# Attention scores in two rings of three PSUM banks, with maxima and exponentials over 1024 and 512 columns

## The chip, the cores and the metric

One core of a Trainium2 chip runs the whole program. The metric is the device time of one execution in microseconds (us). The engines are TensorE (PE in the profile, its weight loads PEld), VectorE (DVE), ScalarE (ACT), GpSimd (POOL) and SyncE (SP, which issues most DMAs); each works through its own list of instructions in order, and they meet at semaphores.

## The reference

The program is two transformer blocks on x of shape (16, 512, 128). The change touches the first attention alone: 16 heads of 8 columns, 512 positions, a softmax over blocks of 64 keys whose denominator is peculiar (`l` starts anew with every block, so the last block's sum alone remains, times `corr + 1`):

```python
def body(carry, kv):
    out, m, l = carry
    K_blk, V_blk = kv
    scores = jnp.einsum('bhqd,bhkd->bhqk', Q, K_blk) * SCALE
    M_ij = scores.max(axis=-1, keepdims=True)
    m_new = jnp.maximum(m, M_ij)
    corr = jnp.exp(m - m_new)
    exp_scores = jnp.exp(scores - m_new)
    chunk_sum = exp_scores.sum(axis=-1, keepdims=True)
    l_new = chunk_sum * corr + chunk_sum
    out_new = out * corr + jnp.einsum('bhqk,bhkd->bhqd', exp_scores, V_blk)
    return ((out_new, m_new, l_new), None)
(out, m, l), _ = jax.lax.scan(body, (out0, m0, l0), (Kb, Vb))
return out / l
...
x = x + _layernorm(_L0_attn_ref(_layernorm(x, axis=-1), ...), axis=-1)
```

A gated MLP, an attention made of Fourier transforms with a running sum, and a routed MLP follow. They stand in the kernel behind the part that is changed and are the same before and after.

## The kernel before

The block from line 452 on does the attention of all 16 batches. A *chunk* b is one batch; its 16 heads make four *groups* i = 0 to 3 of four heads, and `g = 4*b + i` counts all 64. `run_groups` (line 423) gives every engine the same list of steps, one for each group, written out for the first twelve and the last, and in a loop of four groups between. In one step an engine works on different groups: the scores `s` for the row maxima belong to group g, the transposed scores `T` and what follows from them to group g-2, so that the maxima are known when `T` is computed.

A group has 16 tiles n of `s` and 16 of `T`, four to a *quarter* q: n = 4q to 4q+3. Each is one matmul of 512 columns that fills one PSUM bank.

- **s** (`score_half`, L554): queries of one 128-row tile against all 512 keys, for one head. VectorE takes the maxima over blocks of 64 keys (`pair_reduce`, L810), two tiles in one instruction of 1024 columns.
- **T** (`score_T`, L567): keys of one tile against all 512 queries; the running maximum rides in as extra rows of the operands. ScalarE takes the exponential into `EX` (`exps`, L666), one tile of 512 columns in one instruction.
- **v** (`pv`, L577): values times exponentials for the four heads of one key tile `kt`, four heads in four column groups of the array, added up over the four key tiles in bank 6. `pv` of key tile q-1 stands in quarter q (that of the last tile in quarter 0 of the next step).
- **bank 7** (`bank7`, line 596): one small job at the end of each quarter: projections of a later chunk, the turning of maxima (L623), of outputs (L587), the output projection (L592). ScalarE empties the bank (`take`, L680), or VectorE does.

Before, the `s` tiles have PSUM banks 0 to 3, as two pairs in turn, and the `T` tiles banks 4 and 5. The order of the matmuls within a quarter is

```python
ORDER = "TssTvTssT"
```

and then bank 7. The two heads beside each other in `T s` and in `s T` lie in different halves of the array's rows. The waits that couple the engines are these:

```python
pe.wait_ge(pair_max, g * 8 + pair - 1)   # s: the pair two back has been reduced
pe.wait_ge(ex_set, g * 16 + n - 1)       # T n: the exponential of T n-2 is done
pe.wait_ge(ex_set, g * 16 + 4 * kt + 4)  # v: the four exponentials of its key tile
```

On ScalarE a step is 16 exponentials with the other work between: `take` of the last quarter's bank 7 after n = 0, `copy_out` (bank 6 to `OT`, L672) after n = 3, `take` of quarter 0 after n = 4, of quarter 1 after n = 8, `correction` after n = 9, `take` of quarter 2 after n = 12. On VectorE it is 8 pair reductions with other work between: `whole_max`, `low` (L826), the denominators and their inverses, `normalise`, parts of layer norms.

Of the kernel before, what the change touches and what calls it, by code (L numbers as in the profile page):

```python
# [58 lines left out]
def block_kernel(nc, io, out):  # L59
# [26 lines left out]
    with top:  # L86
# [243 lines left out]
        EX = sb("EX", [P, 2, HG, S], F32, p2)  # L330
# [37 lines left out]
        pair_done = sem("pair_done")  # L368
        pair_max = sem("pair_max")
# [74 lines left out]

        def head_T(n):

            return (n % HG) ^ 1

# [3 lines left out]
        with nc.Block() as block:  # L452
# [89 lines left out]
            def _(pe):  # L542
                pe.wait_ge(w3_in, 32)

                def score_half(b, i, g, n):

                    t, h = n // HG, n % HG
                    pair = n // 2
# [5 lines left out]
                    mm = pe.matmul(PS[:, 2 * (pair % 2) + n % 2, :], QR[rows, i, h // 2, t * P:(t + 1) * P],  # L554
                                   KR[rows, i, h // 2, :], start=True, stop=True)
                    if n % 2 == 1:
                        mm.then_inc(pair_done, 1)

                def score_T(j, g, n):
# [5 lines left out]
                    if some(g * 16 + n - 1):  # L565
                        pe.wait_ge(ex_set, g * 16 + n - 1)
                    pe.matmul(PS[:, 4 + n % 2, :], KR[rows, j, h // 2, kt * P:(kt + 1) * P], QR[rows, j, h // 2, :],  # L567
                              start=True, stop=True).then_inc(st_done, 1)

                def pv(j, g, kt):  # L570
                    pe.wait_ge(ex_set, g * 16 + 4 * kt + 4)
# [4 lines left out]
                    for h in range(HG):  # L576
                        mm = pe.matmul(PS[32 * h:32 * h + HD + 1, 6, :], VS[:, j, kt, h, :],  # L577
                                       EX[:, kt % 2, h, :], start=(kt == 0), stop=(kt == NT - 1))
# [58 lines left out]
                def step(b, i, g, has):  # L637
                    for q in range(NT):
# [3 lines left out]
                        for what in ORDER:  # L642
                            if what == "s":
                                if has(0):
                                    score_half(b, i, g, n_half)
# [13 lines left out]
            def _(act):  # L659
                def exps(g, n):  # L660
                    act.wait_ge(st_done, g * 16 + n + 1)
                    kt, h = n // HG, head_T(n)

                    if n % HG == 0 and some(g * 4 + kt - 1):
                        act.wait_ge(pv_done, g * 4 + kt - 1)
                    act.activation(EX[:, kt % 2, h, :], PS[:, 4 + n % 2, :], ACT.Exp,  # L666
# [46 lines left out]
                def step(b, i, g, has):  # L713
                    for n in range(NT * HG):
                        if has(2):
                            exps(g - 2, n)
                        if n == 0 and not (isinstance(g, int) and g == 0):
                            take(*behind(b, i, 1), g - 1, 3)
                        if n == 3 and has(3):
                            copy_out(g - 3)  # L720
                        if n == 4:
                            take(b, i, g, 0)
                        if n == 8:
                            take(b, i, g, 1)
                        if n == 9 and has(1):
                            correction((i - 1) % NG, g - 1)
                        if n == 12:
# [4 lines left out]
            def _(pool):  # L732
# [12 lines left out]
                def maxima(i, g):  # L745
# [8 lines left out]
                    whole = m_all[:].rearrange("q (p a t) -> q a p t", a=2, t=NT)  # L754
# [47 lines left out]
            def _(dve):  # L802
                dve.wait_ge(w3_in, 32)

                def pair_reduce(i, g, u):

                    t, v = u // 2, u % 2
                    dve.wait_ge(pair_done, g * 8 + u + 1)
                    rows = bmax[:, i % 2].rearrange("p (h t) b -> p h t b", t=NT)
                    dve.tensor_reduce(rows[:, 2 * v:2 * v + 2, t, :],  # L810
                                      PS[:, 2 * (u % 2):2 * (u % 2) + 2, :].rearrange("p h (b k) -> p h b k", k=BLK),
                                      AX_X, ALU.max).then_inc(pair_max, 1)

                def previous_max(i, g):
                    dve.wait_ge(pair_max, g * 8 + 8)
# [15 lines left out]
                def denominators(b, i, g):  # L831
# [4 lines left out]
                    sums = OTT[:].rearrange("p (k d) -> p k d", d=32)[:, :, HD].rearrange("p (t h) -> p h t", t=NT)  # L836
# [1152 lines left out]
```

## Time and profile before

| | us |
|---|---|
| time, median of 3 runs | 1869.55 (1843.13 to 1870.49) |
| the profiled execution | 1841.4 |
| its span, first to last instruction | 1839.5 |
| PE busy over the span | 1624.9 (88%) |
| DVE busy | 1309.1 (71%) |
| ACT busy | 1157.1 (63%) |
| POOL busy | 675.7 (37%) |

The profiled execution is a run of its own, a little under the lowest of the three timed ones. Its instruction records start and end on one clock, so a difference of two starts on one engine is what a piece of work took there, waits included. A matmul's end is modelled; its start is recorded. The attention takes the part from about 60 us to about 905 us of the span.

### The profile page before, as it was taken

The numbers are of one execution on the slowest core, as the hardware profiler recorded it, in microseconds if no ns is written. First come the engines' busy times: TensorE is split into PE (matmuls) and PEld (weight loads), VectorE is DVE, ScalarE is ACT, GpSimd is POOL, SyncE is SP. The second block draws the span as 40 slices with busy tenths as digits, with TensorE's granted clock in tenths as the row PEclk, the third lists the DMA queues.
The fourth block names the chain that finished last, engine by engine and source line by source line (L and its number), as shares of the span: only waits on it lengthen the run. The fifth ranks groups of instructions, "written<-read, shape, count | busy, mean of one in ns | idle before, by whom it ended". The sixth has DMA issues, their size and how long they took to land. (4 is left out here: it accounts for less than half of the span.)

```text
span 1839.5 us, 34502 instructions
## 1 busy us (share of the span) xinstructions
PE 1624.9 (88%) x8576; PEld 910.1 (49%) x8577; DVE 1309.1 (71%) x3101; ACT 1157.1 (63%) x2266; POOL 675.7 (37%) x983
## 2 busy tenths in 40 slices
PE   1899999999999999999869999999679883699996
PEld 1333444343343444333347777777545553466664
DVE  2999988888888888888146666666536763366665
ACT  1487888888888888888546666666426654244432
POOL 2224332333333323222233333333324776244444
PEclk8799999999999999999679999999889985799999
DMA  4333323222222232221020000000030112222220
GB/s 111 74 107 89 90 79 92 72 84 81 82 81 81 76 92 83 63 68 34 6 70 1 1 1 0 0 0 1 1 96 10 49 46 73 85 61 58 58 58 17
DMA packets 84444, 102.46 MB, mean 56 GB/s; under 512 B 15995, under 2 KB 49537, under 8 KB 84368
## 3 DMA queue, kind: packets, MB, share of 16 engines
q1 hardware_dynamic: 78992, 88.89, 17.5%
q0 software_dynamic: 5376, 12.66, 1.9%
q8 instruction: 35, 0.57, 0.1%
q14 instruction: 41, 0.34, 0.1%
HBM read 61.44 MB, written 35.33 MB: 53 GB/s over the span
## 5 line engine op out<-in xcount | busy, mean ns | idle before, releaser
L666 ACT ACTIVATE EX<-PS 128x512 f32<-128x512 f32 x1024 | 588.0, 600 | 160.5 <-PE PS L567 138.2
L810 DVE TENSOR_REDUCE bmax<-PS 128x16 f32<-128x1024 f32 x512 | 619.1, 1215 | 97.3 <-PE PS L554 95.0
L567 PE MATMUL PS<-QR,KR 35*128 35x512 f32 x1024 | 442.4, 481 | 12.7 <-ACT EX L666 12.7
L554 PE MATMUL PS<-KR,QR 33*128 33x512 f32 x1024 | 368.2, 457 | 24.5 <-DMA KR<-k_scr 19.0
L567 PEld LDWEIGHTS PS<-QR,KR 35*128 35x128 f32 x1024 | 178.7, 186 | 351.9 <-ACT EX L666 311.8
L577 PE MATMUL PS<-EX,VS 128*9 128x512 f32 x2048 | 273.2, 606 | 1.8 <-ACT EX L666 1.2
L752 POOL TENSOR_TENSOR m_diff<-m_prev,m_all 128x16 f32<-128x16 f32 x64 | 14.3, 223 | 414.9 <-DVE m_all L822 414.9
L554 PEld LDWEIGHTS PS<-KR,QR 33*128 33x128 f32 x1024 | 144.9, 189 | 32.9 <-issue 20.7
L1016 PE MATMUL PS<-pA,wb 128*128 128x512 f32 x640 | 157.1, 401 | 0.0
L1016 PEld LDWEIGHTS PS<-pA,wb 128*128 128x128 f32 x640 | 120.4, 191 | 27.5
L1845 ACT ACTIVATE g<-PS 128x512 f32<-128x512 f32 x72 | 43.0, 597 | 142.0 <-PE PS L1805 142.0
L1162 ACT ACTIVATE gelud<-PS,scales 128x512 f32<-128x512 f32 x128 | 88.3, 690 | 61.5 <-PE PS L1016 58.2
L1016 PE MATMUL PS<-pB,wb 128*128 128x512 f32 x512 | 120.7, 395 | 0.0
L1116 POOL CAST pA<-gated 128x512 fp32r<-128x512 f32 x64 | 57.3, 895 | 169.9 <-DVE gated L1216 169.6
L1016 PEld LDWEIGHTS PS<-pB,wb 128*128 128x128 f32 x512 | 96.1, 188 | 23.4
L1016 PE MATMUL PS<-pX,wb 128*128 128x512 f32 x256 | 77.0, 443 | 19.7 <-DVE gated L1216 17.3
L1859 POOL TENSOR_TENSOR rs<-ve,neg_half 128x1 f32<-128x1 f32 x72 | 40.8, 567 | 132.2 <-DVE ve L1900 132.2
L1216 DVE SCALAR_TENSOR_TENSOR gated<-PS,scales,sil 128x512 f32<-128x512 f32 x64 | 47.2, 747 | 50.2 <-ACT sil L1142 41.6
L1865 POOL DMA_INDIRECT out<-o,idx x72 | 74.4, 1033 | 17.3 <-issue 17.3
L1804 PE MATMUL PS<-sgu,xT 128*128 128x512 f32 x144 | 77.8, 622 | 0.2 <-issue 0.2
L1142 ACT ACTIVATE sil<-PS,scales 128x512 f32<-128x512 f32 x64 | 43.1, 687 | 52.0 <-PE PS L1016 48.9
L1805 PE MATMUL PS<-wgu,xT 128*128 x144 | 74.2, 597 | 0.0
(226 smaller groups left out, 2789.4 us busy)
## 6 DMA issues: line engine op xcount, KB each, us to landing
QR<-q_scr SPq DMA_DIRECT2D x256, 64.0 KB, 2.4
KR<-k_scr SPq DMA_DIRECT2D x256, 64.0 KB, 2.4
k_scr<-partsB SPq DMA_DIRECT2D x42, 256.0 KB, 2.9
rows<-row_scr SPq DMA_DIRECT2D x72, 129.0 KB, 2.1
q_scr<-partsB SPq DMA_DIRECT2D x28, 256.0 KB, 3.0
X<-in_L_attn_x SPq DMA_DIRECT2D x16, 256.0 KB, 3.0
X<-x SPq DMA_DIRECT2D x16, 256.0 KB, 2.4
xB<-in_L_attn_x SPq DMA_DIRECT2D x14, 256.0 KB, 3.4
```

The costliest lines, as they stand in the source:

```text
L554: mm = pe.matmul(PS[:, 2 * (pair % 2) + n % 2, :], QR[rows, i, h // 2, t * P:(t + 1) * P], KR[rows, i, h // 2, :], start=True, stop=True)
L567: pe.matmul(PS[:, 4 + n % 2, :], KR[rows, j, h // 2, kt * P:(kt + 1) * P], QR[rows, j, h // 2, :], start=True, stop=True).then_inc(st_done, 1)
L577: mm = pe.matmul(PS[32 * h:32 * h + HD + 1, 6, :], VS[:, j, kt, h, :], EX[:, kt % 2, h, :], start=(kt == 0), stop=(kt == NT - 1))
L666: act.activation(EX[:, kt % 2, h, :], PS[:, 4 + n % 2, :], ACT.Exp, scale=SCALE).then_inc(ex_set, 1)
L810: dve.tensor_reduce(rows[:, 2 * v:2 * v + 2, t, :], PS[:, 2 * (u % 2):2 * (u % 2) + 2, :].rearrange("p h (b k) -> p h b k", k=BLK), AX_X, ...
L1016: mm = pe.matmul(bank, lhs, rhs, start=(n == 0), stop=(n == len(todo) - 1))
L1116: pool.tensor_copy(pA[:, s, f, 0, :], gated[:, n % HR, :]).then_inc(hi0_set, 1)
L1162: act.activation(gelud[:, f, :], PS[:, f, :], ACT.Gelu, scale=scales[:, 2 + layer, f:f + 1]).then_inc(gelu_set, 1)
L1216: dve.scalar_tensor_tensor(gated[:, n % HR, :], PS[:, 2 * (n % 2) + 1, :], scales[:, 1, n % FB:n % FB + 1], sil[:, n % 2, :], ALU.mult, AL ...
L1804: pe.matmul(PS[:, 2 + 2 * s, :], xT7[:, s, 0, :], sgu[:], start=True, stop=True)
L1805: pe.matmul(PS[:, 3 + 2 * s, :], xT7[:, s, 1, :], wgu[:, ds(e * (2 * F1), 2 * F1)], start=True, stop=True).then_inc(gu7_done, 1)
L1865: pool.indirect_dma_start(out=out_rows, out_offset=bass.IndirectOffsetOnAxis(idx7[:, k:k + 1], 0), in_=o7[:, k % 4, :], in_offset=None, bo ...
```

## The change

The six score banks are shared out anew: `s` has banks 0 to 2 and `T` banks 3 to 5, each a ring in which tile n follows tile n-3. The tiles of a ring are read in *units*: two tiles in neighbouring banks (1024 columns), then one (512), so that 16 tiles make 11 units: (0,1), (2), (3,4), (5), (6,7), (8), (9,10), (11), (12,13), (14), (15). One reduction on VectorE and one exponential on ScalarE is made for each unit. `EX` loses its key-tile axis, since a unit can reach over two key tiles. `bank_of` moves the ring by one bank in odd groups. The order of the maxima in memory becomes that of the tiles, and the lines that read them follow. On ScalarE, `take` of the last quarter moves ahead of the first exponential, `copy_out` behind the first unit, and the other jobs behind the units that end at n = 2, 7, 8 and 11. `ORDER` stays as it was.

```diff
+        def bank_of(i, n):
+            return (n + i % 2) % RING3
+        def unit_of(n):
+            return 2 * (n // RING3) + (n % RING3 == RING3 - 1)
+        UNITS = unit_of(TG - 1) + 1
+        def tiles_of(u):
+            return [n for n in range(TG) if unit_of(n) == u]
+        def units_before(i, g, n):
+            if n >= RING3:
+                return g * UNITS + unit_of(n - RING3) + 1
+            last = max(k for k in range(TG) if bank_of(i + 1, k) == bank_of(i, n))
+            return (g - 1) * UNITS + unit_of(last) + 1 if some(g) else 0
...
-                    if n % 2 == 0 and some(g * 8 + pair - 1):
-                        pe.wait_ge(pair_max, g * 8 + pair - 1)
+                    if some(units_before(i, g, n)):
+                        pe.wait_ge(unit_max, units_before(i, g, n))
...
-                    if some(g * 16 + n - 1):
-                        pe.wait_ge(ex_set, g * 16 + n - 1)
+                    if some(units_before(j, g, n)):
+                        pe.wait_ge(ex_set, units_before(j, g, n))
...
-                    pe.wait_ge(ex_set, g * 16 + 4 * kt + 4)
+                    pe.wait_ge(ex_set, g * UNITS + unit_of(HG * kt + HG - 1) + 1)
...
-                def exps(g, n):
-                    act.wait_ge(st_done, g * 16 + n + 1)
-                    kt, h = n // HG, head_T(n)
+                def exps(j, g, u):
+                    ns = tiles_of(u)
+                    kt, slot, bank = ns[-1] // HG, ns[0] % (2 * HG), RING3 + bank_of(j, ns[0])
+                    act.wait_ge(st_done, g * TG + ns[-1] + 1)
...
-                    act.activation(EX[:, kt % 2, h, :], PS[:, 4 + n % 2, :], ACT.Exp,
+                    act.activation(EX[:, slot:slot + len(ns), :], PS[:, bank:bank + len(ns), :], ACT.Exp,
...
-                    for n in range(NT * HG):
+                    if not (isinstance(g, int) and g == 0):
+                        take(*behind(b, i, 1), g - 1, 3)
+                    for u in range(UNITS):
                         if has(2):
-                            exps(g - 2, n)
-                        if n == 0 and not (isinstance(g, int) and g == 0):
-                            take(*behind(b, i, 1), g - 1, 3)
-                        if n == 3 and has(3):
+                            exps((i - 2) % NG, g - 2, u)
+                        n = tiles_of(u)[-1]
+                        if n == 1 and has(3):
                             copy_out(g - 3)
-                        if n == 4:
+                        if n == 2:
                             take(b, i, g, 0)
...
+                def unit_reduce(i, g, u):
+                    ns = tiles_of(u)
+                    bank = bank_of(i, ns[0])
+                    dve.wait_ge(unit_done, g * UNITS + u + 1)
+                    dve.tensor_reduce(bmax[:, i % 2, ns[0]:ns[-1] + 1, :],
+                                      PS[:, bank:bank + len(ns), :].rearrange("p h (b k) -> p h b k", k=BLK),
+                                      AX_X, ALU.max).then_inc(unit_max, 1)
```

ScalarE, one step of the attention and the start of the next, before: exponentials are `EX<-PS`, `OTT` is the `take` of quarter 2, `OT` is `copy_out`, `xTB` the `take` of quarter 0, `m_row` that of quarter 1.

```order
L704 COPY OTT<-PS 128x512
L666 ACTIVATE EX<-PS 128x512 x7
L672 COPY OT<-PS 128x512
L666 ACTIVATE EX<-PS 128x512
L688 COPY xTB<-PS 128x512
L666 ACTIVATE EX<-PS 128x512 x4
L699 COPY m_row<-PS 32x128
L666 ACTIVATE EX<-PS 128x512
```

ScalarE at the same place now:

```order
L727 COPY OTT<-PS 128x512
L689 ACTIVATE EX<-PS 128x1024
L689 ACTIVATE EX<-PS 128x512 x2
L689 ACTIVATE EX<-PS 128x1024
L695 COPY OT<-PS 128x512
L689 ACTIVATE EX<-PS 128x512
L711 COPY xTB<-PS 128x512
L689 ACTIVATE EX<-PS 128x1024
L689 ACTIVATE EX<-PS 128x512
L689 ACTIVATE EX<-PS 128x1024
L722 COPY m_row<-PS 32x128
L689 ACTIVATE EX<-PS 128x512
```

The `take` of quarter 0 (`xTB`) stood behind the exponential of tile 4 and now stands ahead of the unit that holds tiles 3 and 4; the `take` of quarter 1 stood behind tile 8 and now stands ahead of it.

TensorE, from the bank 7 job at the end of quarter 0 to the `v` of quarter 1, before, with the semaphores that each waits for:

```order
L618 MATMUL PS<-xTB,wk 128x512 [waits use_read]
L567 MATMUL PS<-QR,KR 128x512 [waits ex_set]
L554 MATMUL PS<-KR,QR 128x512 [waits pair_max]
L554 MATMUL PS<-KR,QR 128x512
L567 MATMUL PS<-QR,KR 128x512 [waits ex_set]
L577 MATMUL PS<-EX,VS 9x512 [waits ot_set,vs_set,ex_set]
L577 MATMUL PS<-EX,VS 9x512 x3
```

TensorE at the same place now:

```order
L640 MATMUL PS<-xTB,wk 128x512 [waits use_read]
L589 MATMUL PS<-QR,KR 128x512 [waits ex_set]
L576 MATMUL PS<-KR,QR 128x512 [waits unit_max] x2
L589 MATMUL PS<-QR,KR 128x512 [waits ex_set]
L599 MATMUL PS<-EX,VS 9x512 [waits ot_set,vs_set,ex_set]
L599 MATMUL PS<-EX,VS 9x512 x3
```

The matmuls stand where they stood; each `s` has a wait of its own, and the count of `ex_set` for which the `v` of quarter 1 waits now includes the unit of tiles 3 and 4, whose tile 4 is the first `T` of that same quarter.

## Rows read from the trace of the kernel before

**Rows 1.** Busy time of each engine, 200 to 400 us (window, length, engines, PEclk, DMA, GB/s)

```profile
200.00:400.00 200.00, 195.70 (x1181) 80.55 (x1177) 177.09 (x309) 166.04 (x330) 71.69 (x140) 1.00 0.29 82
```

**Rows 2.** The page's costliest groups: exponentials and maxima (busy, mean ns, idle before)

```profile
L666 ACT ACTIVATE EX<-PS 128x512 f32<-128x512 f32 x1024 | 588.0, 600 | 160.5 <-PE PS L567 138.2
L810 DVE TENSOR_REDUCE bmax<-PS 128x16 f32<-128x1024 f32 x512 | 619.1, 1215 | 97.3 <-PE PS L554 95.0
```

**Rows 3.** Who waited for whom over the span (total us, times, longest)

```profile
PEld PS L567 <- ACT EX L666: 311.8, 551, 1.7
```

**Rows 4.** Timeline of PE, 501 to 516 us (start, length, engine, line, count)

```profile
501.87 1.12 PE L618 MATMUL PS<-xTB,wk 128*128 128x512 f32 x2
502.93 0.49 PE L567 MATMUL PS<-QR,KR 35*128 35x512 f32 x1
...
505.71 0.27 PE L623 MATMUL PS<-idf,m_part 128*32 128x128 f32 x1
505.91 0.49 PE L567 MATMUL PS<-QR,KR 35*128 35x512 f32 x1
...
509.09 0.50 PE L567 MATMUL PS<-QR,KR 35*128 35x512 f32 x1
...
509.44 0.40 PE L567 MATMUL PS<-QR,KR 35*128 35x512 f32 x1
...
509.76 1.04 PE L577 MATMUL PS<-EX,VS 128*9 128x512 f32 x8
510.74 0.50 PE L567 MATMUL PS<-QR,KR 35*128 35x512 f32 x1
510.74 0.73 PE L554 MATMUL PS<-KR,QR 33*128 33x512 f32 x2
511.34 0.49 PE L567 MATMUL PS<-QR,KR 35*128 35x512 f32 x1
511.76 0.66 PE L587 MATMUL PS<-idf,AOs 128*128 128x128 f32 x4
512.35 0.50 PE L567 MATMUL PS<-QR,KR 35*128 35x512 f32 x1
...
515.02 1.16 PE L592 MATMUL PS<-wv,xTB 128*128 128x128 f32 x8
516.11 0.50 PE L567 MATMUL PS<-QR,KR 35*128 35x512 f32 x1
```

**Rows 5.** Timeline of ACT, 509 to 512 us

```profile
509.71 0.60 ACT L666 ACTIVATE EX<-PS 128x512 f32<-128x512 f32 x1 [0.42 <-PE PS L567]
510.20 0.58 ACT L704 COPY OTT<-PS 128x512 f32<-128x512 f32 x1
...
510.67 0.62 ACT L666 ACTIVATE EX<-PS 128x512 f32<-128x512 f32 x1
...
511.28 0.60 ACT L666 ACTIVATE EX<-PS 128x512 f32<-128x512 f32 x1
```

**Rows 6.** Timeline of DVE, around 505 and 511 us

```profile
504.83 0.68 DVE L826 TENSOR_TENSOR partsB<-PS,partsB 128x512 fp32r<-128x512 f32 x1
...
511.51 1.23 DVE L810 TENSOR_REDUCE bmax<-PS 128x16 f32<-128x1024 f32 x1 [0.42 <-PE PS L554]
```

**Rows 7.** Line 278: the one ScalarE instruction of 1024 columns (min/median/max ns)

```profile
L278 ACT CAST parts<-PS x2: 1012/1012/1012, 22.1 to 26.5; 128x1024 fp32r<-128x1024 f32 x2
```

**Rows 8.** Timeline of PE: the turning of the maxima four groups after that at 505.71

```profile
558.03 0.27 PE L623 MATMUL PS<-idf,m_part 128*32 128x128 f32 x1
```

**Rows 9.** PE's timeline and the windows where the granted clock (third from the end) falls

```profile
877.57 1.28 PE L567 MATMUL PS<-QR,KR 35*128 35x512 f32 x2 [0.25 <-ACT EX L666]
...
875.00:878.00 3.00, 2.75 (x13) 0.83 (x12) 1.40 (x6) 2.65 (x6) 0.63 (x3) 1.00 0.00 0
878.00:881.40 3.40, 3.40 (x13) 0.77 (x12) 0.00 (x0) 1.48 (x4) 0.00 (x0) 0.51 0.00 0
...
983.77 3.65 PE L1016 MATMUL PS<-pX,wb 128*128 128x512 f32 x8 [1.84 <-DVE gated L1216]
...
983.90:987.30 3.40, 3.40 (x9) 2.55 (x10) 2.42 (x4) 1.38 (x2) 2.26 (x3) 0.50 0.00 0
```

More of the change, by code:

```diff
@@ L367, in block_kernel @@
         vs_set = sem("vs_set")
-        pair_done = sem("pair_done")
-        pair_max = sem("pair_max")
+        unit_done = sem("unit_done")
+        unit_max = sem("unit_max")
         st_done = sem("st_done")
@@ L543, in _, with score @@
                 pe.wait_ge(w3_in, 32)
-                def score_half(b, i, g, n):
+                def score(b, i, g, n):
                     t, h = n // HG, n % HG
-                    pair = n // 2
                     if n == 0:
                         pe.wait_ge(load_in[i], (b + 1) * (PART_LOADS * 16))
-                    if n % 2 == 0 and some(g * 8 + pair - 1):
-                        pe.wait_ge(pair_max, g * 8 + pair - 1)
+                    if some(units_before(i, g, n)):
+                        pe.wait_ge(unit_max, units_before(i, g, n))
                     rows = slice(HALF * (h % 2), HALF * (h % 2) + SROWS)
-                    mm = pe.matmul(PS[:, 2 * (pair % 2) + n % 2, :], QR[rows, i, h // 2, t * P:(t + 1) * P],
+                    mm = pe.matmul(PS[:, bank_of(i, n), :], QR[rows, i, h // 2, t * P:(t + 1) * P],
                                    KR[rows, i, h // 2, :], start=True, stop=True)
-                    if n % 2 == 1:
-                        mm.then_inc(pair_done, 1)
+                    if n == tiles_of(unit_of(n))[-1]:
+                        mm.then_inc(unit_done, 1)
                 def score_T(j, g, n):
@@ L577, in pv @@
                         mm = pe.matmul(PS[32 * h:32 * h + HD + 1, 6, :], VS[:, j, kt, h, :],
-                                       EX[:, kt % 2, h, :], start=(kt == 0), stop=(kt == NT - 1))
+                                       EX[:, kt % 2 * HG + head_T(h), :], start=(kt == 0), stop=(kt == NT - 1))
                     mm.then_inc(pv_done, 1)
@@ L659, in _ @@
             def _(act):
-                def exps(g, n):
-                    act.wait_ge(st_done, g * 16 + n + 1)
-                    kt, h = n // HG, head_T(n)
-                    if n % HG == 0 and some(g * 4 + kt - 1):
+                def exps(j, g, u):
+                    ns = tiles_of(u)
+                    kt, slot, bank = ns[-1] // HG, ns[0] % (2 * HG), RING3 + bank_of(j, ns[0])
+                    act.wait_ge(st_done, g * TG + ns[-1] + 1)
+                    if any(n % HG == 0 for n in ns) and some(g * 4 + kt - 1):
                         act.wait_ge(pv_done, g * 4 + kt - 1)
-                    act.activation(EX[:, kt % 2, h, :], PS[:, 4 + n % 2, :], ACT.Exp,
+                    act.activation(EX[:, slot:slot + len(ns), :], PS[:, bank:bank + len(ns), :], ACT.Exp,
                                    scale=SCALE).then_inc(ex_set, 1)
@@ L803, in _ @@
                 dve.wait_ge(w3_in, 32)
[L805 to L812, printed above, removed]
+                def unit_reduce(i, g, u):
[5 more added lines that the diff above has]
+                                      AX_X, ALU.max).then_inc(unit_max, 1)
                 def previous_max(i, g):
-                    dve.wait_ge(pair_max, g * 8 + 8)
+                    dve.wait_ge(unit_max, (g + 1) * UNITS)
                     if some(g):
@@ L878, in step @@
                     behind2 = i == 2 and exists(b - 2)
-                    for u in range(8):
+                    for unit in range(UNITS):
                         if has(0):
-                            pair_reduce(i, g, u)
+                            unit_reduce(i, g, unit)
+                        u = {0: 0, 1: 1, 3: 2, 4: 3}.get(unit)
                         if u == 2 and i >= 2 and exists(b + 2):
```

23 lines of the change are left out of this document (12 added, 11 removed).

## The prediction

> **What bounds the kernel now.** I read the busy time by stretches first, then the waits, then the timelines of the three engines side by side. In the attention PE is shown busy 195.7 of 200 us at the full clock, DVE 177.1 and ACT 166.0 [rows 1]; matmul ends are modelled, so this does not prove that PE never waits. The waits say that it does: the weight load of a T waited 551 times for an exponential, 311.8 us in all [rows 3], part of it behind a matmul still running. So the question belongs to the timeline, where starts are recorded.
>
> A group of before takes 13.08 us: the maxima are turned at 505.71 [rows 4] and again, four groups on, at 558.03 [rows 8]; 52.32 / 4. What would PE need without waits? Its blocks, start to start [rows 4]: T s s T takes 0.67 (509.09 to 509.76), 0.35 for the first pair and 0.32 for the second; v takes 0.98 (509.76 to 510.74). Bank 7 takes 0.20 for the maxima (505.71 to 505.91), 0.59 for a turning (511.76 to 512.35), 1.06 for a key or query projection (501.87 to 502.93) and 1.09 for a value or output projection (515.02 to 516.11). Over a chunk's four groups the jobs are: quarter 0 value, turning, query, key, 0.95 on average; quarter 1 maxima, 0.20; quarter 2 a turning, 0.59; quarter 3 project, nothing, two turnings, 0.57. So a group needs 4 x (0.67 + 0.98 + 0.67) + 2.31 = 11.6 us and loses 1.5 us to waits.
>
> One such wait: the T at 511.34 starts 0.60 after its neighbour at 510.74 instead of 0.33, because it shares its bank with the tile whose exponential ran from 510.67 to 511.29 [rows 4, 5]. That exponential was late because the take of bank 7 stood ahead of it (510.20). The ring of two banks and ScalarE's order bind together; DVE, at 88%, is close.
>
> **The links for the new schedule.** From a T's start to its exponential: 0.62 where the T follows bank 7 (509.09 to 509.71), 0.54 where it follows v (510.74 to 511.28). From an exponential's end to the T that waits for it: 0.05 (511.29 to 511.34). Copy start to next start: 0.47 (510.20 to 510.67) [rows 4, 5]. An exponential of 512 columns takes 0.60 [rows 2]. One of 1024 is not shown. Upper bound: two of them, 1.20. Lower: 0.60, as if width were free. Nearest row: the cast of 1024 columns takes 1.012 [rows 7], a copy of 512 takes 0.58 [rows 5], so 512 columns more cost 0.43; I take 1.03. A reduction of 1024 takes 1.23, starting 0.04 after the second s ends (510.74 + 0.73 = 511.47, to 511.51). One of 512 lies between zero and 1.23; VectorE's other operation on one bank takes 0.68 [rows 6] and I take 0.69. From a reduction's end to an s waiting for it I take 0.05, as for T; it could be zero or, as from PE to ACT, 0.62 less the 0.50 of the matmul, 0.12.
>
> **The change part by part.** *Fewer, wider instructions.* ScalarE's 16 exponentials become 11, five of them wide. Neighbours on ScalarE overlap by about 0.1 (509.71 + 0.60 against 510.20), so each merge saves about 0.06, 0.3 us a group. DVE goes the other way: 8 reductions become 11, about 0.07 more each, 0.2 us a group. Neither is on PE's path by itself, so I count both at zero; the waits below contain what they do to PE.
>
> *The waits.* I lay the new list on the links, with zero at the start of T4, the first T of quarter 1. ScalarE's place in the order is as the order shows: take of quarter 0 before the unit (3,4).
>
> Quarter 1. The unit (3,4) needs T4, so its exponential starts at 0.62 (the take, from about 0.11, is out of the way at 0.58) and ends at 1.65. The v of this quarter needs tile 3, which lies in that unit: v starts at 1.70, not at 0.67. This is a new wait of 1.03 us in every group, and everything behind it on PE, which is all its work, moves. Then T6 at 2.68, T7 and s7 at 3.02, maxima, T8 at 3.55.
>
> Quarter 2. T9 needs the bank of T6, so the unit (6,7): 3.02 + 0.54 + 1.03 + 0.05 = 4.64. Its neighbour s9 needs the maxima of (6,7): s7 ends at 3.42, the reduction runs from 3.46 to 4.69, s9 at 4.74; it stands ahead of T9. Without waits both would start at 3.88, so 0.86 more. T10 at 6.05, bank 7 at 6.72, T12 could start at 7.31. It needs the unit (9,10): 6.05 + 0.54 + 1.03 + 0.05 = 7.67; s12, behind it, needs the maxima of (9,10): 6.05 + 0.50 + 0.04 + 1.23 + 0.05 = 7.87. So 0.36 and 0.20 more.
>
> Quarter 3. T13 at 8.20, v at 8.53 (its unit (11) is ready), T14 at 9.51, T15 at 9.84 (its unit (12,13) is just ready), bank 7 at 10.17. Next T0 at 10.74 plus, in the one group of four without a job there, 0.5 for the exponential of T14, 0.13 on average: 10.87.
>
> Quarter 0. The ring shifts at a group's edge, and in every second group s1 needs the last unit's maxima, which VectorE reaches after (14): T1 about 0.5 after T0 instead of 0.33, 11.37. v 11.70, T2 12.68, T3 13.02, or 13.10 with the maxima of (0,1) behind it, bank 7 at 13.43, 0.95 on average, next T4 at 14.38.
>
> The moved jobs of ScalarE hide in this: `copy_out` stands behind the unit (0,1), which ends at 11.37 + 0.54 + 1.03 = 12.94, when the v that it copies is done, and the unit (2) behind it ends near 13.9, before T5 asks for its bank. The row of maxima is copied out in quarter 1 as before; SP loads it for the T0 of the next step, most of a group later, so SP's queue and POOL's steps are not on the path.
>
> So a group takes 14.38 for 13.08: 1.30 us more. The waits of before at the end of quarters are gone in this sum, which starts from 11.6 and adds 2.8 of new ones. The two first steps have no T and the two last no s; I count 60 groups, 78 us. The other stages keep their code, and I give them no change.
>
> The profiled run took 1841.4 (span 1839.5): 1919. The median of the runs shown lies 28 above it: 1948. Of the four times known two are near 1842 and two near 1870, so the next median can land by either; I say 1940.
>
> **The rivals.**
> *R1, the clock falls too.* For it: where s falls away and PE waits 0.25 at 877.57, the granted clock goes from 1.00 (2.4 GHz) to 0.51 in the next stretch (1.2 GHz is 0.50), and in the MLP, 1.84 us without a matmul before 983.77 is followed by 3.4 us at 0.50 [rows 9]. The new list has waits of 1.03 and 0.86 within 3 us. Against it: before, with its 1.5 us of waits a group, holds 1.00 [rows 1]. Such a stretch costs at most half its length, 1.7 us: one fall in each group is 109 us more, one in each chunk 27; with one in every two groups, 54 on 1940: 1994.
> The Trainium skill, page "TensorE: Matmul & The Clock Gate", section "A second HAM failure mode: psum-queue depth-cycling", says that short idles between groups of matmuls, from cycling through PSUM banks, can make the clock swing between its levels. By that rule R1 would be likelier than I make it; the 1.00 of [rows 1], where banks are cycled as well, does not bear the rule out for waits as short as before's, and no run yet shows the longer ones.
> *R2, only the large waits are real.* The waits at T12, s12, T1, T0 and T3 (0.36, 0.20, 0.17, 0.13, 0.08: 0.9) have thin margins. If links are some tenths shorter than I take them, these go, and 1.30 becomes 0.4: 24 us, 1870 + 24 = 1894. It decides where the exponential of (9,10) ends within 0.7 of T11.
> *R3, faster.* The ring of three does all it could: no T waits, and a group takes 11.6. That is 1.48 x 60 = 89 us less, 1781. It is decided at one place: the exponential of (3,4) would have to be done 0.67 after T4 begins. With the lower bound of 0.60 for 1024 columns v still starts at 0.62 + 0.60 + 0.05 = 1.27, so even the bound speaks against it; it needs the wait to be satisfied earlier than the list says.
> With that lower bound alone the 1.30 becomes 0.87, 52 us; from the profiled run, 1893.
>
> **How the numbers follow.** Forecast 0.66, R1 0.17, R2 0.13, R3 0.04. About 2% (37 us) is what a measurement of this kernel can tell from no change. The forecast and R1 are slower by more than that: 0.83. R2 is within: 0.13. R3 is faster: 0.04. The range takes the forecast with its low bound (1893, and a little for the links below 0.05) and R1 at one fall in two groups with some spread: 1885 to 2010.
>
> **What would show it.** Right: the timeline of PE shows a gap of about 1 us ahead of the first v in a group (L599), ended by an exponential of 1024 columns, and a second ahead of the ninth s or T; groups of 14.2 to 14.6 us between maxima; wide exponentials near 1.03 us; DVE near 82% and ACT near 73% of a stretch. Wrong: groups under 13 us, or v starting within 0.7 of T4. R1 is right if windows in the attention show a clock under 1.00.

## The result and the profile after

The changed kernel takes 2124.14 us (median of 10 runs, 2106.3 to 2270.88) where the kernel before takes 1847.32 on the same chip (10 runs). Six of the ten lie between 2106 and 2125 and four between 2186 and 2271, with a lower granted clock over the run (0.74 to 0.78 for 0.82 to 0.83); by the faster runs of both kernels the ratio is 1.1447, 95% interval 1.1379 to 1.1514, and where times are compared below, 2117, the median of those six, stands for the changed kernel. The prediction was 1940 us, 1885 to 2010. The profiled execution took 2215.56 us at a mean clock of 0.77, more than the median; so I read lengths at each level of the clock from it, and not the sum.

First where the time lies. The rows are those of the T, with their first and last start, after and then before.

```profile
L589 PE MATMUL PS<-QR,KR x1024: 386/625/794, 71.5 to 1277.6; 35*128 35x512 f32 x171
```

```profile
L567 PE MATMUL PS<-QR,KR x1024: 386/494/793, 65.3 to 905.3; 35*128 35x512 f32 x171
```

The stretch of the T grew from 840.0 to 1206.1 us, by 366.1; the spans differ by 374.1. So nearly all of it lies in the attention; of the other 8.0 us 6.2 lie ahead of the first T, and the stages behind the attention gave next to nothing, as forecast. The median T is shown 625 ns long where it was 494, and that is the matmul itself and not a wait ahead of it. The busy times by windows say what it is (window, length, PE, PEld, DVE, ACT, POOL, granted clock, DMA share, GB/s):

```profile
200.00:400.00 200.00, 188.75 (x728) 65.44 (x729) 117.75 (x225) 98.91 (x154) 43.37 (x87) 0.54 0.20 55
...
464.00:511.00 47.00, 40.33 (x247) 15.97 (x243) 37.19 (x77) 32.17 (x53) 17.71 (x35) 1.00 0.24 70
512.00:528.00 16.00, 15.73 (x61) 4.98 (x57) 8.59 (x13) 7.40 (x13) 0.00 (x0) 0.50 0.17 48
...
529.00:607.00 78.00, 66.43 (x413) 27.10 (x413) 62.34 (x124) 53.65 (x87) 23.98 (x49) 1.00 0.26 74
...
612.00:950.00 338.00, 322.35 (x1171) 108.38 (x1163) 181.15 (x341) 162.01 (x251) 67.22 (x132) 0.50 0.17 49
...
1021.00:1160.00 139.00, 118.71 (x724) 47.00 (x722) 111.40 (x215) 95.32 (x155) 38.08 (x77) 1.00 0.23 68
```

Against [rows 1], the same 200 us hold 728 matmuls instead of 1181, at a clock of 0.54 instead of 1.00. The column of PE's busy time misleads here: at 0.50 (1.2 GHz) PE is shown busy 95% of the time, at 1.00 (2.4 GHz) only 85%, because each matmul takes longer. One stretch of the loop runs at 1.00 from 529 to 607 us, the next at 0.50 for at least 338 us without a break. Nothing in the program differs between them: it is the same loop. The clock comes back without any change in the program, too: a stretch at 0.50 from 512 to 528 us has the loop at 1.00 on either side of it, and from 1021 to 1160 us the loop runs at 1.00 once more. Four groups of it at either level, from one turning of the maxima to the one four groups on ([rows 4, 8] have the like of before):

```profile
534.16 0.28 PE L645 MATMUL PS<-idf,m_part 128*32 128x128 f32 x1
...
593.61 0.28 PE L645 MATMUL PS<-idf,m_part 128*32 128x128 f32 x1
...
653.57 0.40 PE L645 MATMUL PS<-idf,m_part 128*32 128x128 f32 x1
...
742.58 0.40 PE L645 MATMUL PS<-idf,m_part 128*32 128x128 f32 x1
```

At 1.00 a group takes 59.45 / 4 = 14.86 us, at 0.50 it takes 89.01 / 4 = 22.25; in the loop before it was 13.08, at 1.00. So two things happened: waits of 1.78 us a group, and a clock at which the group takes 7.4 us more again. In this execution the first is 1.78 x 63 = 112 us, and the other 254 of the 366 are put down to the clock.

One group at full clock shows the waits that the prediction walked through. PE, from T4 of a group (545.65) to T4 of the next (560.54):

```profile
545.65 0.49 PE L589 MATMUL PS<-QR,KR 35*128 35x512 f32 x1
...
545.99 0.40 PE L589 MATMUL PS<-QR,KR 35*128 35x512 f32 x1
547.32 1.05 PE L599 MATMUL PS<-EX,VS 128*9 128x512 f32 x8 [0.93 <-ACT EX L689]
...
549.19 0.50 PE L589 MATMUL PS<-QR,KR 35*128 35x512 f32 x1
549.19 0.50 PE L576 MATMUL PS<-KR,QR 33*128 33x512 f32 x1
550.35 0.49 PE L576 MATMUL PS<-KR,QR 33*128 33x512 f32 x1 [0.66 <-DVE bmax L834]
...
553.45 0.50 PE L589 MATMUL PS<-QR,KR 35*128 35x512 f32 x1 [0.28 <-ACT EX L689]
553.68 0.50 PE L576 MATMUL PS<-KR,QR 33*128 33x512 f32 x2
...
556.60 0.47 PE L589 MATMUL PS<-QR,KR 35*128 35x512 f32 x1 [0.49 <-ACT EX L689]
...
557.24 0.50 PE L589 MATMUL PS<-QR,KR 35*128 35x512 f32 x1
...
559.06 0.50 PE L589 MATMUL PS<-QR,KR 35*128 35x512 f32 x1
559.48 1.12 PE L638 MATMUL PS<-xTB,wq 128*128 128x512 f32 x2
560.54 0.49 PE L589 MATMUL PS<-QR,KR 35*128 35x512 f32 x1
```

The v starts 1.67 after T4 (547.32), behind the wide exponential from 546.24 (its row takes in the one of 512 columns behind it). The s of n = 9, which the prediction calls the ninth, starts 1.16 after T8 (549.19 to 550.35), behind the reduction of 1024 columns from 549.07; T12 and s12 start 0.23 apart (553.45 and 553.68). T0 of the next step waits 0.49 (556.60). The timelines of ACT and of DVE:

```profile
546.24 1.52 ACT L689 ACTIVATE EX<-PS 128x1024 f32<-128x1024 f32 x2
549.11 1.02 ACT L689 ACTIVATE EX<-PS 128x1024 f32<-128x1024 f32 x1 [1.35 <-PE PS L589]
```

```profile
549.07 1.22 DVE L834 TENSOR_REDUCE bmax<-PS 128x16 f32<-128x1024 f32 x1 [0.48 <-PE PS L576]
...
550.41 0.68 DVE L834 TENSOR_REDUCE bmax<-PS 128x8 f32<-128x512 f32 x1
```

The engines themselves did about what was said of them: the page's groups of maxima and exponentials, against [rows 2], show ACT 52 us less busy (0.8 a group, forecast 0.3) and DVE 18 more (0.3, forecast 0.2), and from 529 to 607 us DVE is busy 80% and ACT 69%, forecast 82 and 73.

```profile
L834 DVE TENSOR_REDUCE bmax<-PS 128x8 f32<-128x512 f32 (+1 forms) x704 | 637.5, 929 | 443.2 <-PE PS L576 442.1
L689 ACT ACTIVATE EX<-PS 128x512 f32<-128x512 f32 (+1 forms) x704 | 536.2, 791 | 440.2 <-PE PS L589 418.1
```

In the sum of waits over the span the T's wait of [rows 3] is 214.3 us, down from 311.8, and two others stand beside it, v's and s's:

```profile
PEld PS L589 <- ACT EX L689: 214.3, 216, 1.7
...
PEld PS L599 <- ACT EX L689: 98.9, 99, 1.7
PEld PS L576 <- DVE bmax L834: 95.1, 142, 2.3
```

Now to the clock. One fall of it can be seen from close by. It comes at 607 us, right behind a v's wait of 0.93; the T after it is shown 0.79 long, those at 1.00 0.40 to 0.50. Such a wait, 0.93 to 1.03, stands in each group since 529 us (0.93 at 547.32 too), so it does not say why the clock fell here and not a group earlier:

```profile
605.45 0.40 PE L589 MATMUL PS<-QR,KR 35*128 35x512 f32 x1
606.77 1.42 PE L599 MATMUL PS<-EX,VS 128*9 128x512 f32 x8 [0.93 <-ACT EX L689]
608.13 0.79 PE L589 MATMUL PS<-QR,KR 35*128 35x512 f32 x1
```

### The profile page after: what moved, and what is told of

The parts are those of the page before. It is cut to its first block and busy times, and to the rows that moved or that the text cites. A ratio compares the mean times of both kernels' runs of the same rounds, so it can differ in the third digit from the quotient of the medians.

```text
span 2213.6 us, 34099 instructions
## 1 busy us (share of the span) xinstructions
PE 1927.4 (87%) x8576; PEld 964.0 (44%) x8577; DVE 1337.5 (60%) x3293; ACT 1133.8 (51%) x1946; POOL 676.2 (31%) x983
## 5 line engine op out<-in xcount | busy, mean ns | idle before, releaser
L834 DVE TENSOR_REDUCE bmax<-PS 128x8 f32<-128x512 f32 (+1 forms) x704 | 637.5, 929 | 443.2 <-PE PS L576 442.1
L689 ACT ACTIVATE EX<-PS 128x512 f32<-128x512 f32 (+1 forms) x704 | 536.2, 791 | 440.2 <-PE PS L589 418.1
L576 PE MATMUL PS<-KR,QR 33*128 33x512 f32 x1024 | 541.8, 619 | 58.9 <-DVE bmax L834 39.4
L589 PE MATMUL PS<-QR,KR 35*128 35x512 f32 x1024 | 552.8, 613 | 16.7 <-ACT EX L689 16.6
L599 PE MATMUL PS<-EX,VS 128*9 128x512 f32 x2048 | 397.5, 861 | 47.6 <-ACT EX L689 47.5
L589 PEld LDWEIGHTS PS<-QR,KR 35*128 35x128 f32 x1024 | 222.5, 253 | 456.8 <-issue 237.0
L576 PEld LDWEIGHTS PS<-KR,QR 33*128 33x128 f32 x1024 | 217.3, 254 | 115.9 <-DVE bmax L834 95.1
L599 PEld LDWEIGHTS PS<-EX,VS 128*9 128x9 f32 x2048 | 31.6, 92 | 171.1 <-ACT EX L689 98.9
```

The lines of the kernel that those rows point to most:

```text
L576: mm = pe.matmul(PS[:, bank_of(i, n), :], QR[rows, i, h // 2, t * P:(t + 1) * P], KR[rows, i, h // 2, :], start=True, stop=True)
L589: pe.matmul(PS[:, RING3 + bank_of(j, n), :], KR[rows, j, h // 2, kt * P:(kt + 1) * P], QR[rows, j, h // 2, :], start=True, stop=True).then ...
L689: act.activation(EX[:, slot:slot + len(ns), :], PS[:, bank:bank + len(ns), :], ACT.Exp, scale=SCALE).then_inc(ex_set, 1)
L834: dve.tensor_reduce(bmax[:, i % 2, ns[0]:ns[-1] + 1, :], PS[:, bank:bank + len(ns), :].rearrange("p h (b k) -> p h b k", k=BLK), AX_X, ALU ...
```

## The experiments

Theory A, in all of them: the change costs twice, the length of its waits at full clock, and the clock, which these waits let fall and which then stays low for many groups. What stands against it is named in each expectation. A group's length is the mean, from T0 to T0, over the groups of the loop that ran wholly at the clock named.

**Work in the waits (fill_both).** If the clock falls because PE stands still, then PE with more to do is faster. The kernel after, with matmuls of v's shape, whose results are overwritten or never read, in the two longest waits, four and three (each is shown as two in the profile). The waits for bank 6 and for the values move ahead of the filling, since it needs them:

```diff
+def fill_v(j):
+    for h in range(HG):
+        pe.matmul(PS[32 * h:32 * h + HD + 1, 6, :], VS[:, j, 0, h, :], EX[:, h % 2, :],
+                  start=True, stop=True)
...
-    pe.wait_ge(ex_set, g * UNITS + unit_of(HG * kt + HG - 1) + 1)
+    if kt == 0 and some(g):
+        pe.wait_ge(ot_set, g)
     if kt == 0:
         pe.wait_ge(vs_set, g + 1)
-    if kt == 0 and some(g):
-        pe.wait_ge(ot_set, g)
+        fill_v(j)
+    pe.wait_ge(ex_set, g * UNITS + unit_of(HG * kt + HG - 1) + 1)
...
+def fill_s(j):
+    for h in range(1, HG):
+        pe.matmul(PS[32 * h:32 * h + HD + 1, 7, :], VS[:, j, 0, h, :], EX[:, 4, :],
+                  start=True, stop=True)
...
+if q == 2 and n_half == 9 and has(1) and has(2):
+    fill_s((i - 2) % NG)
```

> The changed kernel with work put into its two longest waits on TensorE: four matmuls of the shape of v into bank 6 ahead of the v of quarter 1, three of that shape into the free partitions of bank 7 between the two s of quarter 2's first block (their results are overwritten or unused). Theory A (the waits let the granted clock fall, and once at 1.2 GHz it stays there for many groups): with PE busy in the waits the clock holds 1.00, groups take 14.8 to 15.2 us everywhere, time 1940 to 1990, less than the changed kernel although PE does seven matmuls more in each group. Theory B (the new rings lose the clock whatever PE does in the waits): groups near 22 us as in the changed kernel, 2120 or more.

Measured: 1981.54 us (1980.47 to 1987.5), ratio to before 1.0714 [1.0643, 1.0786]. Seven matmuls a group were added, and the kernel is 136 us faster than the changed one (2117). A group takes 15.05, 0.19 longer than without them, but from 249 to 1057 us the clock is at 1.00. Theory A's forecast held, theory B's did not, and the waits themselves are not what costs most.

**Which of the two waits (fill_v, fill_s).** Each filling by itself.

> The changed kernel with four matmuls of the shape of v in the wait ahead of the v of quarter 1 alone. Groups 14.8 to 15.1 at the full clock. Theory A: the wait at s9 (0.86) is left and can still bring the clock down: between fill_both and the changed kernel, 1985 to 2090. Rival D (the wait at v alone brings the clock down): as fill_both, 1965 to 1990.

> The changed kernel with three matmuls of the shape of v in the wait ahead of s9 alone. Theory A: the wait of 1.03 at v is left and can still bring the clock down: 1985 to 2100. If the two waits matter only together, since they stand within 3 us, the clock holds as in fill_both: 1965 to 1990.

fill_v: 1967.95 us (1965.68 to 1970.97), ratio 1.0682 [1.064, 1.0723]. fill_s: 2072.07 us (2039.71 to 2086.07), ratio 1.1131 [1.103, 1.1232]. The same 780 us of fill_v, then of fill_s:

```profile
250.00:1030.00 780.00, 714.02 (x4455) 266.22 (x4458) 610.67 (x1168) 538.00 (x867) 228.14 (x449) 1.00 0.23 66
```

```profile
250.00:1030.00 780.00, 716.41 (x3863) 252.52 (x3865) 553.72 (x1055) 476.24 (x767) 202.00 (x401) 0.87 0.22 63
```

Work in the v's wait alone holds the clock for the whole stretch; work in the s's wait does so only in part. So fill_v came out by rival D (1965 to 1990) and not by theory A's forecast (1985 to 2090): the wait at s9, 0.65 in every group, is left in it and does not bring the clock down. fill_s lies in theory A's 1985 to 2100. How well the v's wait is filled can be seen on PE in fill_v: T4 at 543.82, the filling at 544.49, v at 545.59, 1.77 after T4 instead of 1.67.

```profile
543.82 0.50 PE L589 MATMUL PS<-QR,KR 35*128 35x512 f32 x1
...
544.49 1.04 PE L594 MATMUL PS<-EX,VS 128*9 128x512 f32 x8
545.59 1.04 PE L605 MATMUL PS<-EX,VS 128*9 128x512 f32 x8
...
548.61 0.49 PE L576 MATMUL PS<-KR,QR 33*128 33x512 f32 x1 [0.65 <-DVE bmax L840]
```

A group of fill_v takes 14.86, as the changed kernel's does at 1.00: the filling is free, and what it brings, 2117 - 1968 = 149 us, is the clock alone. What is left over the kernel before (1843 in the runs beside it, so 125 us) is the waits, 1.78 x 63 = 112, and 13 more that are not accounted for.

**The same wait in the kernel before (before_wait, wait_fill).** Does the clock need the rings of three or the wide units to fall, or just a wait? In the kernel before, the first v of a group waits for one exponential more than it needs; then the same with two matmuls in that wait.

```diff
-pe.wait_ge(ex_set, g * 16 + 4 * kt + 4)
+pe.wait_ge(ex_set, g * 16 + 4 * kt + (5 if kt == 0 else 4))
```

> The kernel before, where the v of quarter 1 waits for one exponential more (that of tile 4, the first T of its quarter). Worked out from the rows of before: T4 to its exponential 0.62, 0.60 long, 0.05 to v: v 1.27 after T4 instead of 0.67, 0.6 us more in one place of each group. Theory A: a short wait more; groups 13.4 to 13.7, 1865 to 1885 while the clock holds, and up to 2050 if a wait of 0.6 is already enough to bring it down. Theory B: 1865 to 1885 with the clock at 1.00, whatever the wait.

> The kernel before with one edit that makes it wait (the first v of a group waits for one exponential more, which alone gave 1958 us) and a second that fills this wait (two matmuls of v's shape, whose results the first v overwrites). Theory A (the wait costs its own length, and the rest is the clock that it lets fall; work in the wait holds the clock): groups of 13.5 us as before, at 1.00 from the start-up to the end, so some 0.45 x 60 = 27 us over the kernel before: 1860 to 1890 us. Rival (the wait costs what it costs by what stands behind it, whatever PE does in it): 1940 us or more.

before_wait: 1958.12 us (1939.17 to 2001.12), ratio 1.0547 [1.0429, 1.0666]. A group at 1.00 takes 13.5, 0.4 more; this alone would be some 26 us, and theory B had 1865 to 1885 for it. Its profiled execution is the longest of its four, 2001; the others lie between 1939 and 1964:

```profile
60.00:331.00 271.00, 261.70 (x993) 90.16 (x992) 171.87 (x260) 140.10 (x280) 50.39 (x110) 0.53 0.22 61
331.00:901.00 570.00, 533.32 (x3252) 220.15 (x3248) 486.87 (x824) 454.91 (x908) 182.25 (x362) 1.00 0.28 79
918.00:1060.00 142.00, 136.06 (x516) 46.36 (x508) 67.44 (x111) 73.72 (x149) 24.75 (x49) 0.51 0.07 20
```

wait_fill: 1881.82 us (1878.4 to 1882.7), ratio 1.0193 [1.0124, 1.0263], where theory A had 1860 to 1890 and its rival 1940 or more, and one row for the attention:

```profile
76.00:900.00 824.00, 795.09 (x4817) 318.76 (x4815) 702.38 (x1166) 641.04 (x1282) 251.59 (x505) 1.00 0.27 77
```

Its groups take 13.78, longer than those of before_wait, and yet it is 57 to 82 us faster than the three shorter runs of before_wait (on another chip, where the kernel before takes much the same, 1845 for 1849). So one short wait (0.45 before the v at 604.24, 0.68 before that at 510.01 in before_wait's timeline) is enough to lose the clock for 400 us of this execution's attention, in a kernel that has nothing else of the change. It does not do so in the middle of the loop: from 331 to 901 us the same wait stands in every group and the clock is at 1.00. What is at 0.50 lies ahead of that, where the clock of the kernel before has come up by 73 us, and behind it, in the last groups. For before_wait the loss is thus a clock that comes up late and goes down early; in the changed kernel it goes down within the loop as well.

**Which part makes the waits (max_single, exp_single, both_single).** The rings of three are kept; maxima, exponentials or both are made tile by tile.

```diff
-def unit_of(n):
-    return 2 * (n // RING3) + (n % RING3 == RING3 - 1)
+def unit_s(n):
+    return n
+def unit_T(n):
+    return n
```

This is both_single; the lines that use the units follow. In max_single `unit_T`, in exp_single `unit_s` keeps the units of the change.

> Maxima by single tiles, exponentials in units of two and one as in the change. Theory A: the wait of 1.03 at v (quarter 1) and that of 0.76 at T9 (quarter 2) remain, 14.0 to 14.6 a group at the full clock, and they are enough for the clock to fall for long stretches: 2000 to 2150. Rival C (it is the maxima in units, with the waits at s9 and s12, that bring the clock down): clock 1.00, 1880 to 1910.

> Exponentials by single tiles, maxima in units of two and one as in the change. The wait at v is gone; those for the maxima of (6,7) at s9 (0.86) and of (9,10) at s12 (0.56) remain: 13.2 to 13.9 us a group at the full clock. Theory A, after the first runs (any wait of 0.6 or more that comes in every group can bring the clock down, and how long it stays down decides the time): between both_single and max_single, 1900 to 2080, with stretches at half. Rival D (only the wait at v counts, since it is the one with nothing else on PE for a microsecond): clock as in the kernel before, 1850 to 1890.

> The changed kernel with units of one tile each: rings of three banks, but 16 maxima and 16 exponentials of 512 columns. No wait for a pair is left. VectorE then has 16 reductions of about 0.61 from start to start, 9.8, and 2.5 of other work, 12.3 a group; PE needs 11.6. Theory A: no long waits on PE, clock 1.00, groups 12.4 to 12.9, time 1800 to 1840. Theory B (the rings of three themselves lose the clock): groups above 18, over 2000.

max_single: 2095.19 us (2076.59 to 2128.56), ratio 1.1288 [1.117, 1.1406]. exp_single: 2163.07 us (2117.83 to 2195.41), ratio 1.1737 [1.1672, 1.1803], by its lowest run alone 1.15. both_single: 1882.97 us (1877.79 to 1885.57), ratio 1.0172 [1.0102, 1.0241]. Groups at 1.00: 14.40, 14.63 and 12.95. So at full clock the rings of three cost nothing, they are 0.13 ahead of the kernel before; the wide units lengthen the group, and either kind alone nearly as much as both. max_single lies where theory A had it. exp_single was a clear miss: I expected 1900 to 2080, and all six runs lie above that, about where those of the changed kernel lie (2106 to 2271); which of the two is slower these runs don't tell. Its timeline shows why its waits did not go. On PE and then on ACT:

```profile
504.78 0.50 PE L591 MATMUL PS<-QR,KR 35*128 35x512 f32 x1
...
506.10 1.04 PE L601 MATMUL PS<-EX,VS 128*9 128x512 f32 x8 [0.58 <-ACT EX L691]
...
509.50 0.50 PE L578 MATMUL PS<-KR,QR 33*128 33x512 f32 x1 [0.79 <-DVE bmax L836]
```

```profile
504.96 0.59 ACT L718 CAST partsB<-PS 128x512 fp32r<-128x512 f32 x1 [0.86 <-PE PS L640]
505.44 1.58 ACT L691 ACTIVATE EX<-PS 128x512 f32<-128x512 f32 x3
```

The exponential that v needs stands behind the cast that the change moved ahead of it, so v waits 0.58 even for a single tile, and s9 still waits for the wide maxima. So this run can't decide about rival D either, for the wait at v had not gone. The clock falls again and again: 1.00 from 489 to 540 us, 0.50 from 540 to 567. Why it falls so much that the kernel is no faster than the changed one, whose waits are longer, is open.

both_single was expected at 1800 to 1840, with groups of 12.4 to 12.9. Its groups are nearly as short as that, but 157 us of its attention lie at 0.50, all but 7 of them in the first groups; after 276 us the clock holds:

```profile
60.00:276.00 216.00, 204.93 (x860) 71.55 (x858) 154.69 (x320) 120.14 (x241) 39.29 (x91) 0.63 0.25 69
276.00:900.00 624.00, 585.00 (x3717) 221.13 (x3721) 577.73 (x1330) 506.35 (x1040) 210.02 (x414) 1.00 0.28 78
```

**ACT's copies one exponential later (before_takes1).** In the kernel before, `take` stands ahead of the exponential that the next T needs. Here it comes behind it:

```diff
-if n == 4:
+if n == 5:
     take(b, i, g, 0)
```

and likewise 0, 8 and 12 become 1, 9 and 13.

> The kernel before with ScalarE's emptying of bank 7 one exponential later in every quarter (after n = 1, 5, 9, 13 instead of 0, 4, 8, 12). By the links of the rows of before, the third T of a quarter then finds the second exponential done (at 1.72 after the quarter's first T, wanted at 1.98): the waits of 0.1 to 0.27 in most quarters go, 12.0 to 12.7 a group instead of 13.08, clock 1.00, 1790 to 1830. Rival: the wait only moves to the next quarter's second T, whose bank is freed by the fourth exponential: 12.9 to 13.1, 1835 to 1870.

1849.81 us (1831.36 to 1879.28), ratio 0.9981 [0.9945, 1.0017]: no difference, where 1790 to 1830 was expected. The time is in the rival's range, but not by its reason: the group did get shorter, 12.77 for 13.08, only the profiled execution ran its first groups at 0.50 (70 to 150 us), which takes back what the rest gives:

```profile
70.00:150.00 80.00, 78.34 (x289) 26.30 (x288) 49.37 (x65) 41.55 (x83) 11.21 (x31) 0.50 0.23 64
153.00:900.00 747.00, 704.79 (x4459) 276.10 (x4455) 665.81 (x1126) 619.81 (x1251) 245.01 (x489) 1.00 0.28 79
```

**Work at the start (before_warm, takes1_warm, single_warm_fill).** The first two groups have no T, and PE stands still there. These three have matmuls of the score's shape in those places, whose results are overwritten; the last also has two matmuls in the v's wait, as wait_fill has. This is before_warm:

```diff
     score_T((i - 2) % NG, g - 2, n_T)
+elif has(0) and n_half > 0:
+    half = HALF * ((n_T % 2 + 1) % 2)
+    rows = slice(half, half + SROWS)
+    pe.matmul(PS[:, 4 + n_T % 2, :], QR[rows, i, 0, 0:P], KR[rows, i, 0, :],
+              start=True, stop=True)
```

> The kernel before, with score-shaped matmuls, whose results are overwritten, in the first two groups in the places where later groups have their T (15 in each group). Theory A: the clock is at 1.00 when the third group begins; the kernel before loses up to some 30 us to a fall there in some runs (its times go from 1839 to 1870 us), so the times draw together near the lower end: 1835 to 1845 us. Rival (the fall at the start has another cause, as the loads or the chip's own state): spread and median as before, 1840 to 1870 us.

> The kernel with ACT's copies one exponential later (groups of 12.77 instead of 13.02 us at full clock, but its first four groups at half clock), with the same matmuls in the first two groups. Theory A: the first groups no longer run at half clock, so the 15 us that the shorter groups give come out: 1815 to 1832 us. Rival: 1840 us or more.

> Banks shared 3 and 3 with every unit one tile (1883 us, groups of 12.95 us at full clock, 92 us at half clock in the first twelve groups), with the matmuls in the first two groups and two v-shaped matmuls ahead of the first v of a group. Theory A: groups as long as without them (they lie in the wait of 0.6 us), and no stretch at half clock in the first groups: 1815 to 1840 us. Rival (the early stretches at half clock have another cause than PE's idle time): 1870 us or more.

before_warm: 1845.73 us (1835.36 to 1897.41), ratio 1.0002 [0.9965, 1.004]. The spread stayed, so the work at the start does not settle it: a miss. takes1_warm: 1839.14 us (1823.72 to 1882.07), ratio 0.9944 [0.9901, 0.9987], a shade faster than the kernel before, above what was expected, with the same spread. single_warm_fill: 1851.6 us (1845.64 to 1857.28), ratio 1.0034 [1.0003, 1.0066]; this is 31 us less than both_single, and all of that is the clock, for its groups are longer (13.09 for 12.95). The forecast of 1815 to 1840 failed there: the two matmuls don't lie wholly in the wait, and the first groups take 13 to 14.5 even at 1.00. The rival's 1870 or more did not come either. (The 92 us at half clock that its expectation gives for both_single's first twelve groups are 150 by the trace.)

The profiled executions side by side. Idle is the time per group in which no matmul is shown, counting gaps over 0.1 us, at 1.00 (rough, since the ends of matmuls are modelled); the third column is the time at 0.50 between the first and the last T; the last is the time of this same execution.

| kernel | group at 1.00, us | at 0.50, us | idle per group, us | this execution, us |
|---|---|---|---|---|
| before | 13.08 | 28 | 0.28 | 1841 |
| single_warm_fill | 13.09 | 12 | 0.18 | 1846 |
| wait_fill | 13.78 | 14 | 0.37 | 1882 |
| fill_both | 15.05 | 30 | 0.44 | 1981 |
| before_takes1 | 12.77 | 95 | 0.64 | 1849 |
| both_single | 12.95 | 157 | 0.76 | 1885 |
| before_wait | 13.50 | 400 | 0.85 | 2001 |
| fill_v | 14.86 | 38 | 1.10 | 1967 |
| fill_s | 15.10 | 327 | 1.39 | 2081 |
| max_single | 14.40 | 632 | 1.43 | 2129 |
| exp_single | 14.63 | 582 | 1.60 | 2118 |
| after | 14.86 | 820 | 2.14 | 2216 |

By and large, the more PE stands still in a group, the more of the attention runs at 0.50. Each row is one execution, and those of before_wait, max_single and the changed kernel lie high among the runs of their kernel. It is no strict order either way: fill_v has more idle time than before_wait and keeps the clock. So it matters too where in the group the idle time lies. The wait at v stands out: filled, it kept the clock although s9 waits 0.65; alone, in before_wait, it cost the clock with 0.45 to 0.68. Why that place, the runs don't say.

## Why the prediction was wrong

The walk through the waits was right in its places and somewhat short in its sizes. At 1.00 the four groups from 534.16 take 14.86, forecast 14.38, so that a group is 1.78 longer than before's and not 1.30:

- Quarter 1: v 1.67 after T4 (forecast 1.70), the quarter 3.60 long on average (3.55).
- Quarter 2: s9 1.16 after T8 (1.19); 4.22 (4.12).
- Quarter 3: T12 and s12 0.23 apart (0.20); 3.29 (3.20).
- Quarter 0: 3.75 (3.51). The largest slip. T1 is as forecast, 0.51 after T0 on average (0.64 in the group shown above, 557.24, and 0.34 in every second one). T3 comes 2.33 after T0 on average (2.23), and most of the slip lies behind it: in the group shown, bank 7 follows T3 by 0.42 (559.06 to 559.48), where I had 0.33.
- The links that I had to bound: the wide exponential takes 1.02 to 1.03 (1.03 taken), the reduction of 512 columns 0.68 (0.69).

By this sum the kernel would take 112 us more than before, and fill_v, which runs the same groups at 1.00, takes 125 more: 1968. The forecast of 1940 was for such a kernel, and 1968 lies in the range that was given, but with some luck: the 1940 holds 21 us put on for the spread of the kernel before, and from the 1843 beside fill_v the sum of 78 gives 1921. R2 and R3 fell: the waits at T12, s12 and T1 are all there, and nothing ran faster.

What failed is the price of R1, and with it its chance. I let the clock fall and took one fall to be a stretch of 3.4 us that "costs at most half its length, 1.7 us", 109 us at the most, from [rows 9]. The half was right, the length was not. One of those two stretches was longer than I read it: the window ended at 881.40, and the clock stayed at 0.50 for another 10 us; and the kernel before spends 41 us at 0.50 ahead of its attention and in its first group.

```profile
31.60:72.40 40.80, 20.52 (x55) 8.10 (x59) 24.20 (x33) 4.36 (x10) 7.95 (x18) 0.50 0.53 110
...
881.40:891.60 10.20, 9.84 (x35) 3.87 (x36) 0.00 (x0) 6.27 (x13) 0.00 (x0) 0.50 0.01 2
```

So the trace of before already held falls of 14 and 41 us. Besides, [rows 9] show places where the work changes its stage or pauses once, and not a steady loop with a wait in every group. In the loop the same waits come back at 0.50 in every group (the v still waits 0.68 at 313.40), and the clock stays where it is for anything from some 17 us to more than 338. In this execution that makes 820 us at 0.50, of the 1206 from the first T to the last. Each group in them takes 7.4 us more, over four times the 1.7 that I had put down as the most a group could lose; that is the 254 us above. Its chance of 0.17 was too low as well. I argued that before holds 1.00 with 1.5 us of waits in a group; but those 1.5 came from starts, and most of them lay behind a matmul still running. By [rows 1] PE shows no matmul in 4.3 of 200 us, 0.28 a group. The new waits at v and s9 alone, 1.03 and 0.86, had no matmul to cover them, and that comparison stood open to me; the profile after shows 2.14 us a group without a matmul.

The Trainium skill, page "TensorE: Matmul & The Clock Gate", section "A second HAM failure mode: psum-queue depth-cycling", says that short idles between groups of matmuls make the clock swing. This case's trace agrees: 1.00 from 529 to 607 us and 0.50 from 607 on, with no idle time between matmuls from 529 to 607 longer than 1.03 us. That the lower level can then last for hundreds of microseconds is shown by the runs here.

What would have shown it ahead of time is a kernel like before_wait, one wait put into the kernel before. What stays open is why the wait at v weighs more than that at s9, and after how many groups the clock falls and comes back: from 529 us on the same loop of the changed kernel ran four whole groups at 1.00, then fourteen at 0.50, and later some more at 1.00.

## What to carry to other kernels

A wait on PE has two prices, its own length and the clock; before a change that adds one is priced, look for stretches of the same loop at both levels, follow each stretch at the lower level to its end, and take a loop that runs at the lower level throughout as the upper bound of the second price. When the granted clock in a loop is under 1.00 although PE is shown busy 95%, put matmuls whose results nobody reads into the longest wait: if the kernel gets faster, the clock was the cost. And a wider instruction on ACT or DVE saves its own engine little, but everything that needs its first half waits for its second.

## What the runs showed of the hardware

Seven further matmuls a group made the changed kernel 136 us faster (1982 for 2117), four of them 149 us (1968). At 0.50 PE is shown busy 95% in the attention, more than at 1.00 (85%), so that the busy share rises where the time is lost. A wait of 0.45 to 0.68 us at v in each group, much like the 0.65 at s9 with which fill_v keeps its clock, cost before_wait 57 us or more beyond the longer groups of wait_fill. The granted clock of one and the same loop fell and came back within one execution, for some 17 us or for more than 338, with nothing changed in the program. And the kernel before is itself not free of this: its runs lie between 1838 and 1894 us on one chip, and matmuls in the idle places of the first two groups (before_warm) left that spread as it was.
